# Mixture of experts in column quads, a reordered block attention and straight steps ahead of a loop nest in a one-core hybrid network

### What does this kernel compute?

```python
# L2 ffn: 8 experts, the best 2 of each token
router_probs = softmax(x @ router_w + router_b)
top_p, top_i = top_k(router_probs, 2);  top_p = top_p / sum(top_p)
expert_out = einsum('bnd,edc->bnec', x, expert_w) + expert_b
out = einsum('bnk,bnkc->bnc', top_p, take_along_axis(expert_out, top_i[..., None], 2))

# L3 attn: blocks of 32 tokens; keys are the 32 tokens and their mean
attn_probs = softmax(where(mask == 0, -1e9, scores + w_bias))
out = einsum('bnqkh,bnkhd->bnqhd', attn_probs + gate, v) @ proj_w + proj_b

# L3 ffn: one step of the scan; am and fm are fixed tables (33 x 19)
op = argmax(h[0, 0, :19])
h = where(am[op], attention(h; wq, wk, wv, wo of op), h)
h = where(fm[op], relu(h @ w1[op] + b1[op]) @ w2[op] + b2[op], h)
```

### What does the change do?

**Experts.** The block-diagonal weights go; `e_w` holds two quads of four experts each, every expert as 32 rows by 32 columns. New matmuls `group_inputs(g)` replicate the 32 channels of group g four times over the partitions, and ScalarE copies the four results (`group_copy`); they are queued behind the logits on TensorE and, for group 0, ahead of the logits' exponential on ScalarE. A product is then one group with the gates of four experts. There are three spread tiles and eight buffers for the products. The experts run as `experts_of(eh)`: after four products and after eight, four matmuls of 32 output columns per half, one for each group. The biases go first. The copy of the second half of `gate_parts` moves from ScalarE to VectorE.

**Block attention.** ScalarE forms the inverse of the sums from a logarithm and an exponential (`block_inverse`) in place of VectorE's reciprocal. The orders on all four engines change. On VectorE the maxima of batch 3 and the turning of batch 2 move up, the products of batches 2 and 3 move behind the search for the first step. POOL takes the weights of batch 2 ahead of the shift of batch 3. TensorE takes the gates of batches 2 and 3 earlier.

**Steps.** Ahead of the nest, which stays, SP, ACT, DVE and PE get two straight copies of a step that only feeds. `look_ahead` reads the table for the next step while the present one still runs; `enter_step` compares the code's two low bits with 2 and goes either into the straight copy or into the nest, whose step number then starts at `base`. The branch hint on PE goes. The bodies are shared by straight copies and nest (`feed_first`, `feed_wide`, `feed_out`).

```diff
@@ shared
-        e_bd = x1[...][:, 0:NT].rearrange("p (e g c) -> p e g c", g=G, c=C)
+        e_w = x1[...][:, 0:EH * C].rearrange("p (h c) -> p h c", h=EH)
-        gated_x = [area(14 + k, 1) for k in range(2)]
+        gated_x = [area(k, 1) for k in (6, 7, 8, 9, 10, 11, 12, 14)]
+        x_group = [area(2 + g, 1) for g in range(G)]
+        tile_of = lambda k: (k % G, k // G)
+        SPREAD_BANK = (4, 6, 0)
+        AHEAD = 2
+        def look_ahead(eng, k, active, op, ahead):
+            eng.wait_ge(ctrl_ready, k + 1)
+            eng.reg_load(op, best8_i[0:1, 0:1])
...
+            eng.reg_load(ahead, next_step[0:1, bass.ds(at, 1)])
+        def enter_step(eng, name, k, active, ahead, base):
...
+            eng.reg_mov(base, k)
+            eng.br_cmp(code & 3, 2, on_true=f"{name}_step{k}", on_false=f"{name}_others", comp_op="IS_EQ")
+            nc.switch_bb(f"{name}_step{k}")
+            eng.reg_mov(active, ahead)
+        def other_steps(eng, name, base, root):
+            eng.reg_mov(base, AHEAD)
+            eng.br(f"{name}_others")
+            nc.switch_bb(f"{name}_others", parent=root)
@@ SP
+            for k in range(AHEAD):
+                best = look_ahead(sp, k, active, op, ahead)
+                code = enter_step(sp, "sp", k, active, ahead, base)
+                at = place_of(best, code)
+                first_weights(k, at)
+                sp.sem_inc(dma_fa, N_STEP)
+                other_weights(k, at)
...
@@ POOL
             block_shift(2)
+            block_weights(2)
             block_shift(3)
-            block_weights(2)
@@ ACT
+            def group_copy(g):
+                act.wait_ge(gate_ps, g + 1)
+                nc.scalar.activation(x_group[g], bank((6, 0, 2, 6)[g], 2), ACT.Copy).then_inc(gate_copied, 1)
+            group_copy(0)
             act.wait_ge(lg_shifted, 1)
             nc.scalar.activation(gate[:, :, :], gate[:, :, :], ACT.Exp).then_inc(lg_exp, 1)
...
+            group_copy(1)
+            group_copy(2)
+            group_copy(3)
...
+            def block_inverse(j):
+                act.wait_ge(o3_ps, j + 1)
+                link(nc.scalar.activation(inverse3[j % 2], bank(4 + j % 2)[:, N:2 * N], ACT.Ln))
+                nc.scalar.activation(inverse3[j % 2], inverse3[j % 2], ACT.Exp, scale=-1.0).then_inc(s3_inverse, 1)
             block_exp(0)
             block_gated(0)
             block_exp(1)
+            block_inverse(0)
             block_exp(2)
+            block_inverse(1)
             block_exp(3)
+            block_gated(1)
             norm_square(6, 0)
             norm_root(6, 0, eps5)
-            block_gated(1)
+            block_inverse(2)
+            block_inverse(3)
@@ DVE
+            V.tensor_scalar(gate_parts[:, half(1)], bank(1)[0:THIRD, :], -1.0, None, ALU.mult).then_inc(split_sb, 1)
+            dve.wait_ge(gate_copied, GROUPS_SB)
+            for k in range(TILES):
+                g, eh = tile_of(k)
+                dve.wait_ge(spread_ps, k + 1)
+                V.tensor_tensor(gated_x[k], x_group[g], bank(SPREAD_BANK[k % 3], 2), ALU.mult).then_inc(gated_sb, 1)
...
-                link(V.reciprocal(inverse3[j % 2], bank(4 + j % 2)[:, N:2 * N]))
+                dve.wait_ge(s3_inverse, j + 1)
...
             block_added(3)
+            block_maxima(3)
             block_normed(1)
-            block_maxima(3)
+            block_turned(2)
             block_residual(0)
-            block_turned(2)
-            block_normed(2)
             last_weights()
             block_turned(3)
             link(norm_half(6, 0, h4))
             link(V.transpose(h_t, h4[0:C, 0:C]))
             find_step(h_t, link).then_inc(ctrl_ready, 1)
+            block_normed(2)
             block_normed(3)
@@ PE
+            def group_inputs(g):
+                r = slice(C * g, C * g + C)
+                for h in range(2):
+                    last = T.matmul(bank((6, 0, 2, 6)[g] + h), diag_wide[r, :], xn[r, half(h)], start=True, stop=True)
+                last.then_inc(gate_ps, 1)
+            pe.wait_ge(filled, FILLED["experts"])
+            for g in range(G - 1):
+                group_inputs(g)
+            pe.wait_ge(gate_copied, 1)
+            group_inputs(G - 1)
             pe.wait_ge(gate_sb, 1)
...
+            def experts_of(eh):
+                pe.wait_ge(gated_sb, G * (eh + 1))
                 for h in range(2):
+                    for g in range(G):
+                        last = T.matmul(bank(2 + h)[C * g:C * g + C, :], e_w[:, eh, :],
+                                        gated_x[G * eh + g][:, half(h)], start=False, stop=(eh == EH - 1),
+                                        skip_group_check=True)
...
+            for k in range(3, 7):
+                spread_gate(k)
+            experts_of(0)
+            spread_gate(7)
+            experts_of(1)
...
             gates_result(0)
-            block_result(0)
-            last_centred(0)
             pe.wait_ge(vm3_sb, 2)
             block_gates(2)
+            block_result(0)
+            block_gates(3).then_inc(v3_ps, 1)
+            last_centred(0)
             last_variance(0)
             block_output(2)
-            block_gates(3).then_inc(v3_ps, 1)
             block_output(3)
...
+            look_ahead(pe, 0, active, op, ahead)
+            root = nc.cur_bb
+            for k in range(AHEAD):
+                enter_step(pe, "pe", k, active, ahead, base)
+                pe.sem_inc(attn_pe, ATTN_PE)
+                pe.wait_ge(normed, 2 * 4 + 1)
+                feed_first(k)
+                feed_wide(k)
+                if k + 1 < AHEAD:
+                    look_ahead(pe, k + 1, active, op, ahead)
+                feed_out(k)
+            other_steps(pe, "pe", base, root)
             with ExitStack() as nest:
-                i = every_step(nest, pe, active, op)
+                i = every_step(nest, pe, active, op, base)
                 code, attends, feeds = step_flags(pe, active)
-                pe.br_cmp(attends, 0, on_true="pe_keeps", on_false="pe_attends", comp_op="IS_EQ").branch_hint(far)
+                pe.br_cmp(attends, 0, on_true="pe_keeps", on_false="pe_attends", comp_op="IS_EQ")
```

More of the change, by code:

```diff
@@ L2439, in _ @@
             spread_gate(0)
+            pe.wait_ge(gate_copied, GROUPS_SB)
             spread_gate(1)
+            pe.wait_ge(gate_copied, GATES_SB)
+            spread_gate(2)
             pe.wait_ge(dma_ex, n_ex)
[L2442 to L2448 removed]
+            for h in range(2):
+                T.matmul(bank(2 + h), eb_bd, gate_t[:, half(h)], start=True, stop=False, skip_group_check=True)
@@ L2575, in _, with feed_first @@
             active, op = step_registers(pe, "pe")
+            ahead, base = first_registers(pe, "pe")
+            def feed_first(i):
+                hold(pe, ffn_act, FFN_ACT * i + ACT_FREE - 1)
+                hold(pe, dma_f, 32 * i + 32)
+                T.matmul(first_hid, w1_4[0:C, :], h4[0:C, 0:1], start=True, stop=False, skip_group_check=True)
+                T.matmul(first_hid, b1_row, one_row[0:1, 0:1], start=False, stop=True,
+                         skip_group_check=True).then_inc(first_pe, 1)
@@ new lines, in widen, with feed_wide @@
+            def widen(h, groups):
+                for g in groups:
+                    r = slice(C * g, C * g + C)
+                    last = T.matmul(bank(4 * h + g), w1_4[r, :], h4[r, half(h)], start=True, stop=True)
+                return last
+            def feed_wide(i):
+                hold(pe, summed, SUMS * i + SUM_FREE - 1)
+                widen(0, range(G)).then_inc(ffn_pe, 1)
+                hold(pe, dma_g, 32 * i + 32)
+                hold(pe, first_act, i + 1)
+                T.matmul(first_out, hid_first, w2_first, start=True, stop=False, skip_group_check=True)
+                T.matmul(first_out, one_row[0:1, 0:1], b2_row, start=False, stop=True,
+                         skip_group_check=True).then_inc(first_pe, 1)
+                hold(pe, ffn_act, FFN_ACT * i + ACT_FREE)
+                hold(pe, summed, SUMS * i + SUM_FREE)
+                widen(1, range(G - 1))
+                hold(pe, ctrl_ready, i + 2)
+                widen(1, (G - 1,)).then_inc(ffn_pe, 1)
@@ new lines, in feed_out @@
+            def feed_out(i):
+                hold(pe, dma_w2b, 16 * i + 16)
+                for h in range(2):
+                    hold(pe, ffn_act, FFN_ACT * i + ACT_FREE + h + 1)
+                    hold(pe, ffn_dve, FFN_DVE * i + DVE_FREE + h + 1)
+                    for g in range(G):
+                        last = T.matmul(bank(4 * h)[C * g:C * g + C, :], w2_4,
+                                        hid[:, g * NT + h * HALF:g * NT + (h + 1) * HALF],
+                                        start=True, stop=True)
+                    last.then_inc(ffn_pe, 1)
```

298 lines of the change are left out of this document (165 added, 133 removed).

### Where does the old version spend its time?

One profiled execution on the slowest core, in us unless ns is written; L12 is line 12 of the kernel. 1 busy time (PEld: TensorE's weight loads), 2 busy tenths in 40 slices (PEclk: granted clock), 3 DMA queues, 4 the chain that ended last, 5 costly groups with the idle time before them and its releaser, 6 DMA issues.

```text
span 572.5 us, 8879 instructions
## 1 busy us (share of the span) xinstructions
PE 411.4 (72%) x3300; PEld 199.0 (35%) x3308; DVE 458.5 (80%) x573; ACT 198.0 (35%) x228; POOL 345.8 (60%) x310
## 2 busy tenths in 40 slices
PE   6875864548767677767686789997937399895664
PEld 2562323313222222222232233555734243663111
DVE  1998999699999999999999933799986653996133
ACT  2656886213333333333333216241002103612122
POOL 5767300749998998899789843158787750242100
PEclk8978896678999999999999999997557599658766
DMA  8660014565565556555655000000000010000001
GB/s 275 220 150 2 10 60 108 117 141 135 140 170 146 154 147 178 147 147 166 165 147 163 20 1 13 2 1 2 2 2 3 0 24 0 2 3 2 9 11 37
DMA packets 29836, 46.16 MB, mean 81 GB/s; under 512 B 18456, under 2 KB 19900, under 8 KB 28764
## 3 DMA queue, kind: packets, MB, share of 16 engines
q1 hardware_dynamic: 27356, 45.15, 29.2%
q0 software_dynamic: 2368, 0.37, 0.5%
q10 hardware_dynamic: 64, 0.00, 0.0%
HBM read 43.60 MB, written 1.11 MB: 78 GB/s over the span
## 4 chain that ended last, share of the span: by engine, by line
DVE 25%; PE 24%; issue 15%; POOL 10%; ACT 2%; DMA 0%; DVEq 0%; SPq 0%; PEld 0%; POOLq 0%; PEldq 0%; ACTq 0%
DVE hC L1627 11%; PE ps L2228 5%; PE ps L2106 3%; DVE hst L1606 3%; POOL dBu L951 3%; PE ps L2434 2%; POOL work L1032 2%; PE ps L2472 2%; POOL work L1037 2%; PE ps L2637 2%; DVE work L1606 2%; POOL work L1021 2%; PE ps L2314 1%; PE ps L2346 1%; DVE work L1916 1%
## 5 line engine op out<-in xcount | busy, mean ns | idle before, releaser
L1235 ACT ACTIVATE ps<-work,a_neg 128x1020 f32<-128x1020 f32 x64 | 71.2, 1115 | 150.1 <-DVE hst L1606 99.1
L2244 PE MATMUL ps<-hC,ident 128*128 128x512 f32 x256 | 122.2, 599 | 0.0
L1606 DVE TENSOR_TENSOR_SCAN hst<-ps,dBu 128x1024 f32<-128x1024 f32 x43 | 98.0, 2279 | 2.6 <-POOL dBu L951 2.5
L2228 PE MATMUL ps<-late,pick_state 96*128 96x512 bf16 x128 | 40.2, 397 | 65.4 <-DVE hC L1627 64.1
L935 POOL DMA_INDIRECT hit<-in_L_attn_edge_values,tab_i x64 | 65.1, 1017 | 31.1 <-DMA hit<-in_L_attn_edge_values,tab_i 18.8
L951 POOL TENSOR_TENSOR dBu<-work,dA 128x1024 f32<-128x1024 f32 x32 | 75.4, 2357 | 10.4 <-DMA dA<-b_rows_all 4.0
L2244 PEld LDWEIGHTS ps<-hC,ident 128*128 128x128 f32 x256 | 49.3, 193 | 43.2 <-issue 34.8
L951 POOL TENSOR_TENSOR dBu<-work,b_sb 128x1024 f32<-128x1024 f32 x16 | 39.6, 2475 | 38.7 <-DVE dA L1535 36.4
L1627 DVE TENSOR_TENSOR hC<-hst,ps 128x1024 f32<-128x1024 f32 x43 | 51.2, 1191 | 1.8 <-PE ps L2228 1.8
L1606 DVE TENSOR_TENSOR_SCAN work<-ps,dBu 128x1024 f32<-128x1024 f32 x21 | 47.9, 2279 | 1.4 <-POOL dBu L951 1.3
L2228 PEld LDWEIGHTS ps<-late,pick_state 96*128 96x128 bf16 x128 | 7.9, 98 | 116.9 <-DVE hC L1627 113.7
(11 more groups left out here) (388 smaller groups left out, 811.4 us busy)
## 6 DMA issues: line engine op xcount, KB each, us to landing
dA<-b_rows_all SPq DMA_DIRECT2D x64, 256.0 KB, 4.0
b_sb<-b_rows_all SPq DMA_DIRECT2D x32, 256.0 KB, 4.1
work<-b_rows_all SPq DMA_DIRECT2D x32, 256.0 KB, 4.0
work<-in_L_attn_edge_index SPq DMA_DIRECT2D x6, 1024.0 KB, 6.8
dA<-in_L_attn_edge_index SPq DMA_DIRECT2D x1, 1024.0 KB, 5.4
dBu<-in_L_attn_edge_index SPq DMA_DIRECT2D x1, 1024.0 KB, 8.8
hit<-in_L_attn_edge_values,tab_i POOLq DMA_INDIRECT x64
late<-work SPq DMA_DIRECT2D x12, 64.0 KB, 2.0
```

Of the source, the lines that this page charges most:

```text
L1235: nc.scalar.activation(dst[:, :, 1:], src[:, :, 1:], ACT.Exp, scale=a_neg[:, n:n + 1]).then_inc(dA_sb, 1)
L1606: V.tensor_tensor_scan(h_buf[i % 3], dA_ps[k], dBu[:, k, :], 0.0, ALU.mult, ALU.add).then_inc(scan_done, 1)
L2228: last = T.matmul(bank(2 + h), pick_state[:, n, :, :].rearrange("p v i -> p (v i)"), parts[:, j * NT + h * HALF:j * NT + (h + 1) * HALF], ...
L2244: last = T.matmul(bank(6 + h), ident[:, :], hC[:, i % 2, h * HALF:(h + 1) * HALF], start=False, stop=(n == S - 1))
```

### How fast was the old version?

| | us |
|---|---|
| three runs | 574.85, 576.94, 577.08 |
| their median | 576.94 |
| profiled execution | 574.1 |
| its span | 572.5 |
| PE busy | 411.4 (72% of the span) |
| DVE busy | 458.5 (80%) |
| POOL busy | 345.8 (60%) |
| ACT busy | 198.0 (35%) |

### Did it help?

New time over old: 0.9615, so faster.

The changed kernel took 554.36 us in the median (551.79 to 561.07, 4 runs) against 575.89 us for the kernel before: a ratio of 0.9615, 95% interval 0.9572 to 0.9658. Run again beside other kernels (e1) it took 552.58 us (551.09 to 555.69, 6 runs) against 577.15, ratio 0.9568 (0.9544 to 0.9593). The forecast was 556.8 us. The first profiled execution, 561.07 us, counts as a slow run and is not in the ratio; it lost 5.5 us in the window attention, ahead of all that the change touches. That execution too, with 555.69 us, was the slowest of its six.

A forecast was written before the change was run, and what follows sets the result against it. Bounds taken: TensorE in the experts, VectorE in block attention, sequencers in the feeding steps. Gains 8.9 + 7.0 + 4.2 = 20.1 us take the profiled 574.1 to 554.0; 2.8 carried over gives 556.8 us, range 548.5 to 565.0.

The forecast's parts named there:

- rival (a): Exit: its code is there in time, TensorE's exit 3.4 us shorter, VectorE last to drain, 554.0 us; chance 0.18.
- Experts, forecast 8.9: Experts: quads overlap and VectorE's eight products become the bound; 8.9 us gained, 6.0 with the clock down.
- rival (c): Experts: the quads don't overlap, sixteen matmuls of 0.86 us in turn eat the gain, 565.7 us; chance 0.03.
- two bounds that I let cancel: Ahead of the experts: exponential up to 1.0 us later behind the group copy, against gates' transposes falling from 3.62 to 1.8.
- I take 467.95, as the experts of before ran at 2.4 GHz: Experts: the sum into X starts at 467.95, the early end of 467.95 to 468.75, assuming the high clock.
- Block attention, forecast 7.0: Block attention: second residual at 525.85 instead of 532.85, 7.0 us gained; 4.8 at 1.2 GHz, 8.5 with an earlier clock rise.
- All from the order of VectorE's and POOL's queues: Block attention: the claim that reordering these two queues makes the whole gain of 7.0 us.
- Steps and exit, forecast 4.2: Feeding steps: starts gain 1.0 and 5.3 us, clock 1.5, TensorE's exit grows 4.6; 4.2 us gained, bounds 2.5 to 7.8.
- up to 2.9 us of it may go, I take 1.5: Second feeding step: time at 1.2 GHz after the pause, of which 1.5 us was taken as saved without the pause.
- Rival (b): Low clock: TensorE's new holes leave gains of 6.0, 4.8 and 2.5 us, about 1 lost in the norm, 564.6; chance 0.20.
- (d): Steps: not recognised as feeding only, both run in the loop, third term about zero, 561 us; chance 0.05.
- (e): Exit: each turn of the walk out of the nest pays 3.4 us again, up to 597 us, slower; chance 0.02.

The follow-up runs named there:

- e4: Changed kernel, with each engine looking ahead once more after the second straight step and branching round the nest when no step is left: 547.97 us, ratio 0.9497.
- e7: Changed kernel with block attention in its new order, but VectorE's reciprocal in place of ScalarE's logarithm and exponential: 559.54 us, ratio 0.9696.
- e2: Changed kernel with ScalarE taking the logits' exponential ahead of the first group copy: ratio 0.9558.
- e5: Changed kernel with seven idle matmuls filling TensorE's holes in the router: 550.63 us, ratio 0.9561.
- e8: Changed kernel with a hint, placed in the second straight step, for TensorE's branch out of the innermost body: 557.46 us, ratio 0.9672.

### Why was the prediction right, and where it was not?

The direction held, each of the three stages gained, and the total is near. The total is closer than its terms: 20.1 us were forecast, and 18.5 lie between the profile of before and that of e1 (3.8 in the experts, 8.4 in block attention, 5.7 in steps and exit, 0.5 ahead of them). The experts fell short by 5.1 us in this execution, and the other two stages were 1.4 and 1.5 above their terms: that the total is near is in part luck. By the medians the change gained 21.5 us, and 24.6 when run again. By the prediction's own sign, "wrong if any of the three stages moves by less than its worse bound", the experts' term failed in both profiles of the kernel: 5.6 and 3.8 us, with a worse bound of 6.0.

Some of its sums slip, none by much. The exponential's 447.4 leaves out a part of its own terms, two matmuls of 1.7 us and a copy of 1.1 behind 443.3, which give 447.8. At the low clock block attention's term is 7.0 less 2.1, so 4.9 and not 4.8, and that of steps and exit 4.2 less 1.5, so 2.7 and not 2.5. Without the late code the latter is 7.0, as rival (a) has it, and not 7.8, so the lower end of the range should have stood 0.8 us higher.

**Experts, forecast 8.9.** Once the products run, the stage is as forecast: at the high clock VectorE is the bound, products stand 1.13 us apart, and 10.32 us follow the first, for 10.15 forecast. The quads overlap: two of them, eight matmuls of two passes each, took 1.92 us at the high clock, where in turn, at the prediction's 0.86 a matmul, they would have taken 6.9, so rival (c) falls. Two steps missed. First, "two bounds that I let cancel" did not cancel in the kernel's own profiles: the exponential did come late, by 0.9 us in the first profile and 1.4 in e1, but the transposition of the gates (L2410 of before is this one, not that of the parts) took 3.62 us, as before: the extra matmuls did not raise the clock in time, and it stood at 0.50 from 450 to 454 us in e1 and in e4. The first product came 25.75 to 26.94 us after X in the nine profiles with these queues ahead of it, against 25.90. Second, "I take 467.95, as the experts of before ran at 2.4 GHz" holds in some executions only: ten of the twelve profiles with the new experts had the clock up during the products, but the two of the kernel itself did not, at a price of 2.3 and 3.9 us. The worse bound, 6.0, was made from one late spread; in e1, with the clock low, the biases' matmuls (3.77 us) and the first quads (2.48 us) hold up two. So the stage gave 5.6 and 3.8 us in those two, and 8.9 in e4.

**Block attention, forecast 7.0: 7.1 and 8.4.** Step by step, in us after X of the experts, measured in e1: maxima of batch 3 forecast at 35.2, measured at 35.4; the first residual forecast at 39.2, measured at 39.1; batch 3 turned by 42.5, measured by 42.6; the second residual forecast at 49.0, measured at 47.6 (49.0 in the first profile). "All from the order of VectorE's and POOL's queues" holds with one thing added: a reciprocal is itself a long instruction in that queue, and by e7 the new order with the reciprocals kept gains only 2.6 us, so more than half of the gain hangs on their removal. The clock stayed up to the second residual, as taken.

**Steps and exit, forecast 4.2: 5.7 (e1).** The first start won 1.08 us (1.0 forecast), the distance of the two starts 5.56 (5.3), TensorE's exit grew by about 4.6 us from its last matmul to its drain (4.6 forecast), and TensorE took VectorE's place as the last to drain. The mis-sized term is the clock of the second step, "up to 2.9 us of it may go, I take 1.5": from its first matmul to its last it took 8.87 us before and 6.16 after, 2.7 less. Where the clock was low for some 6 us of the first step (e2 to e5) and not for 10 as in e1, the two starts stood 7.95 to 8.14 us apart instead of 9.68. What the prediction put no price on is SyncE's walk: it too goes through the nest, and its store waited 1.9 us for that in the first profile; TensorE's longer walk covered it, and e4 took both away.

The Trainium skill, Runtime: NRT & Kernel Launch, section Instruction fetch mechanics, has a taken branch outside the present two pages wait for the fetch of its target. The 3729 ns of L702 fit that; no run here shows the fetch itself.

**Rivals.** Rival (a) named 554.0 us, almost the result, and is refuted all the same: the late branch was there, and TensorE drained last. A time that fits does not show its mechanism. Rival (b), the low clock, occurs in the experts of both profiles of the kernel; in the other two stages the clock was up where (b) has it low, at the last projection and in the second step. It may make a part of the spread between 551 and 556 us. The step was recognised on all engines (d). Of (e) nothing is seen in the changed kernel, where each turn of the walk costs 0.21 us; in e8 a single turn took 7.5 us, of a cause that no run shows.

### What carries over to other kernels?

Where a stage is a chain of waits between two engines, the time after the change is set by the engine that was second: count its instructions back to back, here eight products 1.13 us apart, and then look for what is queued ahead of the other engine's answers at the lower clock. A long elementwise instruction in the queue of the busiest engine costs all that stands behind it, so four reciprocals of 1.75 us were worth moving to an engine with idle time; the order of the queue by itself gave 2.6 us. This kernel did not end with its store but with TensorE's walk out of the loops: look at every engine's drain, and let an engine that has nothing left jump to the end instead of walking out of its loops.

### What did the runs show that was not expected?

The granted clock differs between executions of the same instructions: from 458 to 466 us TensorE was busy without a break, by the profile, at 1.2 GHz in e1, and in e4 the same matmuls ran at 2.4 GHz from 455.5 on. In the first profile the clock was up at the first product (464.2), fell at about 466.3 with TensorE busy throughout, and was up again from 473. The Trainium skill, TensorE: Matmul & The Clock Gate, section What's actually happening, says that activity releases the throttle, and that the moment of the rise varies between runs of one kernel. The profiles agree with the second; against the first stand the 8 us of e1.

A branch hint can cost more than it saves: 475 ns instead of 3.7 us for the hinted branch, then 7532 ns for the next one, and no effect at all on another branch of the same sequencer (3836 ns).
